# Two FP4 feed-forward blocks of a transformer stack, worked tile by tile

## The diff under test

Both halves of x are normalised together and their chains interleaved on VectorE: a step waits for the count that its own chain reached (`put`, `till`), and the step of the other half stands between. ScalarE makes the magnitudes of x and of every tile of h, so the steps that extracted the exponent go. From there h is worked in tiles, two chains interleaved; products stay in PSUM; VectorE rounds each tile, POOL only dequantises all but the last. In the first FFN the down products have banks of their own, and the statistics of the next layer norm are taken behind each residual. The filler matmuls between the products and the transposes of h (WARM_H, 28 and 10), those before the down products and the single-buffer waits of a half go.

Core of the diff; lines removed can be seen in the kernel above.

```diff
+    def put(self, ins):
+        ins.then_inc(self.sem, 1)
+        self.n += 1
+        return self.n
+    def till(self, value):
+        self.e.wait_ge(self.sem, value)
...
+        def ln_tiles(e, src, tiles):
+            for t in tiles:
+                last = e.bn_stats(st[:, t, :], src[:, t, :])
+            return last
         def ln_stats(e, ch, l, src, tiles):
...
+            if l != 4:
+                ln_tiles(e, src, range(tiles)).then_inc(s_st, 1)
             e.wait_ge(s_st, l + 1)
             for t in range(tiles):
...
+        DOWN_BANK = (1, 1, 0, 4)
+        def f_tile(r, k):
+            return TB * r + k
+        def x_pair(r, p):
+            nt = FT[r] // 2
+            v = xn[:, nt * p:nt * p + nt, :].rearrange("p t d -> p (t d)")
+            n = nt * D
+            return v, [w[:, p, 0:n] for w in (q_xs, q_e, q_m)], [w[:, p, 0:n // BLK] for w in (q_sc, q_ri)]
+        def h_buffer(buf, k):
+            n = buf.shape[2] // 2
+            return buf[:, k // 2, k % 2 * n:(k % 2 + 1) * n]
+        def h_product(k):
+            return PS[:, 4 + k % 2, 0:I4]
+        def h_magnitude(k):
+            return PS[:, 2 + k % 2, 0:I4]
+        def on_pool(r, k):
+            return k < FT[r] - 1
+        def pool_tiles(r, k):
+            return (FT[0] - 1) * r + k + 1
...
+            def product(k, half):
+                e.wait_ge(s_fxT, 2 * r + k // nt + 1)
+                if k >= 2:
+                    e.wait_ge((s_hr, s_hx)[half], f_tile(r, k) - 1)
+                e.matmul(PS[:, (2, 4)[half] + k % 2, 0:I4], xT[:, k * P:(k + 1) * P], wgu[:, half * I4:(half + 1) * I4],
+                         start=True, stop=True).then_inc((s_ga, s_up)[half], 1)
+            def h_t(k):
+                i = f_tile(r, k)
+                if on_pool(r, k):
+                    e.wait_ge(s_qhp, pool_tiles(r, k))
+                else:
+                    e.wait_ge(s_qhd, r + 1)
+                at(e, s_hqT, i - 1)
+                for c in range(3):
+                    last = e.transpose(PS[:, 6 + k % 2, c * P:(c + 1) * P], h_buffer(f_hq4, k)[:, c * P:(c + 1) * P], ident[:, :])
+                last.then_inc(s_tph, 1)
+            def down(k):
+                e.wait_ge(s_hqT, f_tile(r, k) + 1)
+                bank = DOWN_BANK[k] if r == 0 else 1 - k
+                cols = k * P if r == 0 and k == 1 else 0
+                for c in range(3):
+                    last = e.matmul(PS[:, bank, cols:cols + D], f_hT[:, k // 2, k % 2, c, :], wd[:, c, :],
+                                    start=(c == 0), stop=(c == 2), skip_group_check=True)
                 last.then_inc(s_dn, 1)
             keep_warm(e, 6, WARM_QUANT[r])
...
+            x_t(0)
+            keep_warm(e, 6, WARM_COPY - 1)
+            product(0, 0)
+            product(0, 1)
+            if r == 0:
+                product(1, 0)
+                product(1, 1)
+                x_t(1)
+                for k in range(2, FT[r]):
+                    product(k, 1)
+                    product(k, 0)
+                    h_t(k - 2)
+                down(0)
+                down(1)
+                h_t(2)
+                h_t(3)
+                down(2)
+                down(3)
+            else:
+                x_t(1)
+                product(1, 0)
+                product(1, 1)
+                h_t(0)
+                down(0)
+                h_t(1)
+                down(1)
         def fp4_act(e, r, l):
...
+            nt = FT[r] // 2
+            ln_act(e, l, FT[r])
+            def x_magnitude(p):
+                xs, mag, t = x_pair(r, p)[1]
+                e.wait_ge(s_xx, 2 * r + p + 1)
+                e.activation(mag, xs, ACT.Abs, scale=2.0 ** 22 - 2.0).then_inc(s_xa, 1)
+            def x_t(p):
+                e.wait_ge(s_fxt, 2 * r + p + 1)
                 e.activation(xT[:, nt * p * P:nt * (p + 1) * P], PS[:, 0, 0:nt * P], ACT.Copy).then_inc(s_fxT, 1)
...
+            def silu(k):
+                e.wait_ge(s_ga, f_tile(r, k) + 1)
+                e.activation(h_buffer(f_sg4, k), PS[:, 2 + k % 2, 0:I4], ACT.Silu).then_inc(s_sg, 1)
+            def magnitude(k):
+                e.wait_ge(s_hx, f_tile(r, k) + 1)
+                e.activation(h_magnitude(k), h_buffer(q_xs, k), ACT.Abs, scale=2.0 ** 22 - 2.0).then_inc(s_ha, 1)
+            def h_t(k):
+                e.wait_ge(s_tph, f_tile(r, k) + 1)
+                e.activation(f_hT[:, k // 2, k % 2, :, :].rearrange("p c m -> p (c m)"), PS[:, 6 + k % 2, 0:I4P], ACT.Copy).then_inc(s_hqT, 1)
+            x_magnitude(0)
+            x_magnitude(1)
+            x_t(0)
+            silu(0)
             if r == 0:
+                silu(1)
+                x_t(1)
+                magnitude(0)
+                magnitude(1)
+                silu(2)
+                h_t(0)
+                silu(3)
+                h_t(1)
+                magnitude(2)
+                magnitude(3)
+                h_t(2)
+                h_t(3)
                 ln_table(e, 4)
+            else:
+                x_t(1)
+                silu(1)
+                magnitude(0)
+                magnitude(1)
+                h_t(0)
+                h_t(1)
+            def x_apply(p):
+                ln_apply(e, src_x, range(nt * p, nt * p + nt))
...
+            def x_scaled(p, inverse):
+                v, (xs, mag, t), (sc, ri) = x_pair(r, p)
+                ch.till(inverse)
+                e.scalar_tensor_tensor(blocks(xs), blocks(v), 2.0 ** -22 - 1.0, bc(ri, ri.shape[-1]), ALU.mult, ALU.mult).then_inc(s_xx, 1)
+            def x_sum(p):
+                xs, mag, t = x_pair(r, p)[1]
+                e.wait_ge(s_xx, 2 * r + p + 1)
+                e.wait_ge(s_xa, 2 * r + p + 1)
+                return ch.put(e.scalar_tensor_tensor(t, mag, CLAMP, xs, ALU.max, ALU.add))
+            def x_round(p, total):
+                xs, mag, t = x_pair(r, p)[1]
+                ch.till(total)
+                return ch.put(e.scalar_tensor_tensor(xs, mag, CLAMP, t, ALU.max, ALU.subtract))
+            def x_done(p, rounded):
+                v, (xs, mag, t), (sc, ri) = x_pair(r, p)
+                ch.till(rounded)
+                e.tensor_tensor(blocks(v), blocks(xs), bc(sc, sc.shape[-1]), ALU.mult).then_inc(s_qx, 1)
...
+            def h_prod(k):
+                i = f_tile(r, k)
+                e.wait_ge(s_sg, i + 1)
+                e.wait_ge(s_up, i + 1)
+                e.tensor_tensor(h_product(k), h_buffer(f_sg4, k), h_product(k), ALU.mult).then_inc(s_hm, 1)
...
+            def h_scaled(k, inverse):
+                ch.till(inverse)
+                e.scalar_tensor_tensor(blocks(h_buffer(q_xs, k)), blocks(h_product(k)), 2.0 ** -22 - 1.0, bc(h_scales(k)[1], NB4),
+                                       ALU.mult, ALU.mult).then_inc(s_hx, 1)
+            def h_round(k):
+                e.wait_ge(s_hx, f_tile(r, k) + 1)
+                e.wait_ge(s_ha, f_tile(r, k) + 1)
+                xs, t = h_buffer(q_xs, k), h_buffer(q_m, k)
+                ch.till(ch.put(e.scalar_tensor_tensor(t, h_magnitude(k), CLAMP, xs, ALU.max, ALU.add)))
+                dst = xs if on_pool(r, k) else h_product(k)
+                e.scalar_tensor_tensor(dst, h_magnitude(k), CLAMP, t, ALU.max, ALU.subtract).then_inc(s_hr, 1)
+                if not on_pool(r, k):
+                    e.wait_ge(s_hr, f_tile(r, k) + 1)
+                    e.tensor_tensor(blocks(h_buffer(f_hq4, k)[:, 0:I4]), blocks(h_product(k)), bc(h_scales(k)[0], NB4), ALU.mult)\
+                        .then_inc(s_qhd, 1)
+            def residual(k0, k1):
+                e.wait_ge(s_dn, f_tile(r, k1))
+                bank = DOWN_BANK[k0] if r == 0 else 1 - k0
+                xv = src_x[:, k0:k1, :].rearrange("p t d -> p (t d)")
+                return e.scalar_tensor_tensor(xv, PS[:, bank, 0:(k1 - k0) * D], 0.5, xv, ALU.mult, ALU.add)
+            ln_stats(e, ch, l, src_x, FT[r])
             wait_stage(e, l)
+            x_apply(0)
+            x_apply(1)
+            max0 = x_max(0)
+            max1 = x_max(1)
+            clamp0 = x_clamp(0, max0)
+            clamp1 = x_clamp(1, max1)
+            inverse0 = x_inverse(0, clamp0)
+            x_scaled(0, inverse0)
+            inverse1 = x_inverse(1, clamp1)
+            x_scaled(1, inverse1)
+            total0 = x_sum(0)
+            total1 = x_sum(1)
+            rounded0 = x_round(0, total0)
+            rounded1 = x_round(1, total1)
+            x_done(0, rounded0)
+            x_done(1, rounded1)
+            for k in range(0, FT[r], 2):
+                h_prod(k)
+                maxima = h_max(k)
+                h_prod(k + 1)
+                clamped = h_clamp(k, maxima)
+                maxima = h_max(k + 1)
+                inverse = h_inverse(k, clamped)
+                h_scaled(k, inverse)
+                clamped = h_clamp(k + 1, maxima)
+                inverse = h_inverse(k + 1, clamped)
+                h_scaled(k + 1, inverse)
+                h_round(k)
+                h_round(k + 1)
```

(144 more changed lines are left out.)

## What the kernel has to compute

```python
def fp4_quant_dequant(x):                       # along the last dim, BLOCK = 16
    xb = x.reshape(shape[:-1] + (shape[-1] // BLOCK, BLOCK))
    scale = jnp.maximum(jnp.max(jnp.abs(xb), axis=-1, keepdims=True) / 6.0, 1e-12)
    idx = jnp.searchsorted(_MID, jnp.abs(xb / scale))
    return (_GRID[idx] * jnp.sign(xb / scale) * scale).reshape(shape)

def fp4_linear(x, w):
    return jnp.einsum('bsk,nk->bsn', fp4_quant_dequant(x), fp4_quant_dequant(w))

def _L1_ffn_ref(x, w_gate, w_up, w_down):       # H = 128, I = 352
    h = jax.nn.silu(fp4_linear(x, w_gate)) * fp4_linear(x, w_up)
    return fp4_linear(h, w_down)

x = x + 0.5 * moe(ln(x));  x = x + attn0(ln(x));  x = x + 0.5 * moe(ln(x))
x = x + 0.5 * _L1_ffn_ref(ln(x), ...)           # first FFN
x = x + attn1(ln(x))
x = x + 0.5 * _L1_ffn_ref(ln(x), ...)           # second FFN
```

## Where the time went without the edit

| what | value |
|---|---|
| time, median of 3 runs | 322.65 us (321.9 to 355.58) |
| the profiled execution: its own time, span of its slowest core | 325.15 us, 323.4 us |
| spans of the eight cores | 318.7 to 323.4 us |
| busy, share of the span: PE, DVE, ACT, POOL | 88%, 64%, 59%, 22% |
| chain that ended last, by engine | PE 61%, DVE 13%, DMA 11% |
| first FFN: stretch 230 to 254 us; second: 304 us to the end | granted clock 1.00 in both |

### Profiler output for the unedited kernel

How to read it: one execution, slowest core, us unless ns; L and a number is a source line. 1 busy time by engine, 2 the same in 40 slices (tenths; PEclk the granted TensorE clock), 3 DMA queues, 4 the chain that set the end, 5 groups by cost and what they waited for, 6 DMA issues and landing times.

```text
span 323.4 us, 6549 instructions; the slowest of 8 cores (318.7 to 323.4 us)
## 1 busy us (share of the span) xinstructions
PE 284.1 (88%) x2349; PEld 198.5 (61%) x2349; DVE 208.4 (64%) x626; ACT 192.3 (59%) x426; POOL 71.7 (22%) x78
## 2 busy tenths in 40 slices
PE   4854778699979999999999998999989898998875
PEld 1621346574555756666675775848869767765754
DVE  3492373248777868586754434884798579777594
ACT  4530793248697877969697773400522557999511
POOL 6000000006553534525250110000005214300012
PEclk9995558789999999999999999999999999999999
DMA  7999999700784929697789999940200000000000
GB/s 169 315 329 348 330 330 314 255 1 27 152 151 85 172 70 205 159 223 144 183 164 311 286 337 343 343 171 4 83 1 2 0 1 2 0 2 2 2 2 16
DMA packets 14614, 48.80 MB, mean 151 GB/s; under 512 B 2198, under 2 KB 4566, under 8 KB 10486
## 3 DMA queue, kind: packets, MB, share of 16 engines
q1 hardware_dynamic: 14390, 48.26, 53.0%
q10 hardware_dynamic: 192, 0.12, 0.3%
HBM read 37.23 MB, written 0.13 MB: 116 GB/s over the span
## 4 chain that ended last, share of the span: by engine, by line
PE 61%; DVE 13%; DMA 11%; SPq 6%; issue 4%; ACT 3%; POOL 1%; POOLq 0%; DVEq 0%; ACTq 0%
DMA W<-in_w 11%; PE PS L893 11%; PE PS L910 9%; PE PS L269 5%; SPq L1408 5%; PE PS L845 4%; PE PS L846 4%; PE PS L866 4%; PE PS L940 3%; PE PS L316 3%; PE PS L299 2%; PE PS L839 2%; SPq L1404 2%; PE PS L1025 2%; PE PS L873 2%
## 5 line engine op out<-in xcount | busy, mean ns | idle before, releaser
L1049 ACT ACTIVATE scr<-SS,nmax 128x512 f32<-128x512 f32 (+1 forms) x96 | 65.6, 684 | 10.4 <-DVE nmax L1180 10.3
L893 PE MATMUL PS<-ident,scr 128*128 128x128 f32 x352 | 55.2, 276 | 1.4 <-ACT scr L1049 0.6
L893 PEld LDWEIGHTS PS<-ident,scr 128*128 128x128 f32 x352 | 41.1, 140 | 24.1 <-issue 17.5
L269 PE MATMUL PS<-ident 128*128 128x128 f32 x344 | 47.5, 290 | 3.2 <-DVEq L219 1.6
L269 PEld LDWEIGHTS PS<-ident 128*128 128x128 f32 x344 | 44.5, 203 | 6.6 <-DVEq L219 2.1
L1180 DVE CUSTOM_DVE_ANT_0 SS<-PS,W 128x512 f32<-128x512 f32 x64 | 43.4, 678 | 0.9 <-PE PS L839 0.7
L1160 DVE RECIPROCAL rsum<-sums 128x1 f32<-128x1 f32 x96 | 15.4, 162 | 28.9 <-PE PS L846 15.4
L299 PE MATMUL PS<-W,mTm 128*8 128x256 f32 x256 | 17.8, 425 | 9.3 <-DMA W<-in_w 8.5
L316 PE MATMUL PS<-W,hTm 128*8 128x128 f32 x512 | 19.9, 316 | 6.3 <-DMA W<-in_w 5.9
L803 ACT ACTIVATE PT_odd<-PS 128x512 f32<-128x512 f32 x32 | 18.9, 591 | 8.6 <-PE PS L893 8.6
L803 ACT ACTIVATE PT_even<-PS 128x512 f32<-128x512 f32 x32 | 18.9, 590 | 8.6 <-PE PS L893 8.6
(11 more groups left out here) (242 smaller groups left out, 550.1 us busy)
## 6 DMA issues: line engine op xcount, KB each, us to landing
W<-in_w SPq DMA_DIRECT2D x32, 1024.0 KB, 16.1
KH_odd<-gat SPq DMA_DIRECT2D x16, 128.0 KB, 3.2
KL_odd<-low_bits SPq DMA_DIRECT2D x16, 128.0 KB, 3.8
wqkv<-in_wqkv SPq DMA_DIRECT2D x1, 1536.0 KB, 39.0
KH_even<-gat SPq DMA_DIRECT2D x12, 128.0 KB, 3.2
KL_even<-low_bits SPq DMA_DIRECT2D x12, 128.0 KB, 4.0
QS_odd<-scr SPq DMA_DIRECT2D x8, 128.0 KB, 4.1
QS_odd<-low_bits SPq DMA_DIRECT2D x8, 128.0 KB, 4.2
```

What stands on the lines that cost most here:

```text
L269: e.matmul(PS[:, bank, 0:P], ident[:, :], ident[:, :], start=True, stop=True)
L893: last = e.transpose(PS[:, 2 + u % 2, k * P:(k + 1) * P], PP[:, u % 4, k * P:(k + 1) * P], ident[:, :])
L1049: e.activation(PP[:, u % 4, 0:wd_], scaled(U)[:, 0:wd_], ACT.Exp, bias=nmax[:, u % 4:u % 4 + 1], scale=-1.0, accum_out=sums[:, u % 4:u % 4 ...
```

## Measured

New time over old: 1.0244, so slower.

The changed kernel takes 330.91 us in the median (329.26 to 355.13) where the kernel before takes 322.76. The ratio is 1.0244, 95% interval 1.0153 to 1.0336: slower by about 2.4%. Both medians include one execution in which the cores of a die stood at a lower clock (355.13 and 355.58 us); the ratio leaves these out and compares 329.26, 329.44 and 332.39 us with 321.9, 322.65 and 322.88. The profiled execution of the changed kernel is the one of 332.39 us. Its span is 330.7 us on its slowest core, core 3; the cores span 323.8 to 330.7 us (before 318.7 to 323.4).

A forecast was written before the change was run, and what follows sets the result against it. VectorE was taken to set the pace in both FFNs. No change in the first, about +1.2 us in the second and +0.9 us for part of the clock risk gave 324.8 us, range 320 to 330.

The forecast's parts named there:

- +1.2 us for the new order of work: Both FFNs together: no change in the first, the second about 1.2 us later.
- plus 0.9 for a part of the clock risk: Between products and down: fillers go, PE under half busy for some 13 us, its clock may fall; 0.9 us added.
- the prediction's worst case: Clock falls in the first FFN and stays low into the attention: 331 us; slower by over 2% had chance 0.18.
- x quantised 2 us earlier, first h product no earlier: First FFN: both halves of x quantised near 236.2 instead of 238.2 us, first h product about 238.3, before 238.22.
- First FFN unchanged but for the clock: First FFN: the statistics end near 254.6 against 254.72 us, counted as no change.
- Second FFN 1.2 us longer: Second FFN: tile 0's dequantised h at 318.45 instead of 317.16 us, so the end comes about 1.2 us later.
- That chain is unchanged: Second FFN: PE's transpose and down for tile 0, then tile 1, still take 4.3 us to the last residual's end.

## Looking back

### Why the prediction was wrong

The measured 330.91 us lie outside the range of 320 to 330 us, and the ratio of 1.0244 is on the side of slower by over 2%, which had a chance of 0.18 (the interval begins at 1.0153). That the range was missed by 0.9 us is partly chance: two of the three executions that the ratio compares took 329.26 and 329.44 us, inside it. The forecast of 324.8 us was the sum of +1.2 us for the new order of work and +0.9 us for a risk that TensorE's clock falls. The second term was too small by far more than that.

**The main cause is the clock.** With 49 identity multiplications put back where PE idles, sized to the gaps, and VectorE's work untouched, the clock stays at 1.00 through the transposes and down products and the kernel goes from 1.0244 to 1.0047 times the kernel before. Measured by stretch, on the six cores that never stood at 0.81, the two FFNs together take 4.7 to 5.7 us less than in the changed kernel, which is 1.5 to 1.8% of the kernel. Taking such multiplications out of the old kernel alone makes that one slower too, by 0.9% (0.5 to 1.3).

**The step that failed is "plus 0.9 for a part of the clock risk".** The mechanism was named rightly (the fillers between the products and the transposes of h go, PE idles, the clock falls), but it was weighed as an unlikely event and went into the sum with 0.9 us, where it measured 4.7 to 5.7. It happened in both FFNs on all eight cores. On core 0 PE was busy 1.00 us from 235 to 238 us at full clock, and between 238 and 239 us the clock fell to 0.50; in the second FFN PE had nothing at all from 312 to 316 us. Against the run with the multiplications back, the first FFN loses 2.3 to 3.6 us (27.51 to 28.78 against 25.18) and the second 2.1 us (19.31 against 17.22). Both hit PE when it is on the path: down products of 0.94 us took 1.65. That a clock gate halves the array's rate once it runs out of work is also what the Trainium skill says (TensorE: Matmul & The Clock Gate, section "HAM oscillation — how this bites in real kernels"). The traces agree: 1.00 before the gap, 0.50 behind it.

**It also reached into the attention, as the prediction's worst case had it, though on few cores.** In the profiled execution the clock was still 0.50 when the attention began on cores 2, 3 and 6 and stayed there for 4.2 to 4.6 us; that cost core 6 1.8 us. On cores 2 and 3 the clock was then full until about 262 us and stood at 0.81 from there into the second FFN; their attention took 55.2 and 55.5 us instead of 50.4. Such cores make the profiled execution (332.39 us) longer than the others, but the loss doesn't need them: on core 0, which had full clock in the attention, first FFN, attention and second FFN together lost 5.7 us (2.4, 0.35 and 2.9) against the old kernel, and the two other executions, in which no core's mean clock was under 0.92 (0.88 and 0.90 on cores 3 and 2 of the profiled one), took 329.26 and 329.44 us, 2.1% more than the old kernel. That the fall in the FFN brings on the 0.81 is not shown. The profiles with the multiplications back have none, but neither has that of the old kernel without them, where the clock had fallen as well; and in one execution of the unchanged old kernel cores 2 and 3 took 341.9 us at mean clocks of 0.87 and 0.88 while the others took 318 to 320. The Trainium skill (TensorE: Matmul & The Clock Gate, section "Seeing it yourself") tells of a current limiter that sets a whole die to 13/16, which is 0.81. Here two cores of a die stood there while the other two had 1.00, so the level agrees and the reach does not; the measurement decides.

**x quantised 2 us earlier, first h product no earlier: right.** Forecast were x quantised 6.9 us behind the aggregation of the layer norm's statistics and the first h product 9.0 us behind it. Measured were 6.5 and 8.7; in the old kernel they came 8.9 and 8.9 us behind it. The interleaved chain on VectorE gained, and the wait for PE (2.19 us of idle VectorE) took it back, because the first half is no longer ready ahead of the second.

**First FFN unchanged but for the clock: right.** Forecast were about 25.3 us; with the clock full it takes 25.18, against 25.4 before. The two added rounding steps of each tile and the waits of tiles 2 and 3 seem to be paid for by the shorter end and the cheaper independent steps; no run takes these apart.

**Second FFN 1.2 us longer: right in cause, 0.4 us too large.** With the clock full it is 0.84 us longer (17.22 against 16.38). VectorE now rounds tile 0 too, so its dequantised h comes 13.28 us behind the aggregation at PE, where it was 12.44; from there PE's chain takes 3.95 us against 3.94. The forecast was too large at the second h product: it was put 9.0 us behind the aggregation and came at 8.5. Rounding tile 0 ahead of the scaling of tile 1 gives 0.27 us back, which shows that tile 0's release sets the end. "That chain is unchanged" failed in the changed kernel as it stands: it took 6.03 us, all of it the clock.

**No term for the attention.** It is 0.35 us longer on every core whose clock is full in it, with the multiplications put back or without them. The statistics are ready when the stage begins, so POOL's memset of 2048 columns, which used to run beside the statistics, now runs beside the four steps that normalise x. The first two of them take 896 and 700 ns instead of 341; all four took 1.12 us before and take 1.47. First the timeline of the changed kernel, core 0, then its four normalising steps and the first three of them (duration in ns, shortest, median and longest):

```profile
253.00 1.80 POOL L1444 MEMSET VS<- 128x2048 f32 x1 [4.87 <-SPq L232]
```

```profile
L268 DVE TENSOR_SCALAR xn<-x,mv,rstd x4: 330/518/896, 254.0 to 255.1; 128x128 f32<-128x128 f32 x4
...
L268 DVE TENSOR_SCALAR xn<-x,mv,rstd x3: 330/700/896, 254.0 to 254.9; 128x128 f32<-128x128 f32 x3
```

With the memset held back until x was normalised the four steps took 1.11 us, but the next step on VectorE, also reading and writing SBUF alone, took 1.04 instead of 0.36 us, and the attention grew by another 0.43 us. The Trainium skill (SBUF — State Buffer, section "Who interferes with whom") has VectorE and GpSimd share a port pair: a VectorE instruction in a two-port mode, which tensor_scalar can enter, and a GpSimd one take it in turn, and whoever issues first holds it for the whole instruction. The traces agree: all the steps held up are tensor_scalar and end just behind the memset (memset to 254.80 us, steps to 254.9 and 255.0; with the memset held back 259.45 and 259.60), while the statistics steps beside the same memset in the old kernel took 275 to 294 ns, no more than without it.

### What to carry to other kernels

Filler multiplications on PE are part of the schedule: when a change moves the waits, ask first where PE will idle and whether what follows is on the path, and price that at the lower clock as the likely case. Size them to the gap in the trace, since too many cost at least as much as too few: with 96 calls in place of 49 the FFNs grew by 4.7 and 3.4 us at full clock, with none they grew by 2.3 to 3.6 and 2.1. Separate the clock from the change before judging the change: with the multiplications back and tile 0 rounded first, the new order takes 0.9997 of the old kernel's time (0.9973 to 1.002), so the interleaving itself gained nothing here. And a stage whose start comes earlier relative to its neighbours meets other neighbours; look at what POOL does in that moment.

### What the runs showed of the hardware

- The clock fell without a single long gap: PE was idle for 1.88 us, busy for about 0.8, idle for 1.13, and the fall lies in that second gap.
- The moment of the fall differs between cores that do the same work: in the second FFN the clock of core 0 fell about 2 us behind PE's last product, that of core 4 about 4.5 us behind it.
- On VectorE two 352-column steps that don't depend on each other start 0.44 us apart, against 0.55 for dependent ones; that is what interleaving two chains is worth, a tenth of a microsecond a step.
- A memset of 2048 columns on POOL (1.80 us) holds up a 128-column fp32 tensor_scalar of VectorE that reads and writes SBUF: 896 ns instead of 341, and a 256-column one 1.04 us instead of 0.36.
